# RWKV layer with an int8 product on eight cores: identity products behind the first turn, another order of loads and calls

**Profile.** How to read it: one execution, slowest core, us unless ns; L and a number is a source line. 1 busy time by engine, 2 the same in 40 slices (tenths; PEclk the granted TensorE clock), 3 DMA queues, 4 the chain that set the end, 5 groups by cost and what they waited for, 6 DMA issues and landing times.

```text
span 153.0 us, 2442 instructions; the slowest of 8 cores (141.9 to 153.0 us)
## 1 busy us (share of the span) xinstructions
PE 139.0 (91%) x768; PEld 123.0 (80%) x768; DVE 121.3 (79%) x296; ACT 113.7 (74%) x211; POOL 52.1 (34%) x57
## 2 busy tenths in 40 slices
PE   6619699999979997997899999999999999999991
PEld 6517567888868786875799888899889999999991
DVE  0579799999999999999999969819578584747343
ACT  3260679999999999998899969995374957394510
POOL 2124407756353313561209120091321702330070
PEclk9965999999999999999988888888888888888887
DMA  3799892000000000000000000000001000100101
GB/s 86 182 244 298 257 305 73 0 6 0 0 0 0 0 0 6 0 0 0 0 4 2 0 0 0 4 0 4 0 4 65 4 0 0 69 0 5 68 2 69
DMA packets 6223, 6.72 MB, mean 44 GB/s; under 512 B 577, under 2 KB 5954, under 8 KB 6210
## 3 DMA queue, kind: packets, MB, share of 16 engines
q1 hardware_dynamic: 6066, 6.44, 14.3%
q10 hardware_dynamic: 144, 0.13, 0.3%
HBM read 5.52 MB, written 1.05 MB: 43 GB/s over the span
## 4 chain that ended last, share of the span: by engine, by line
PE 62%; ACT 23%; issue 5%; DVE 4%; DMA 3%; POOL 1%; ACTq 0%; DVEq 0%; POOLq 0%
PE bank L1579 20%; PE bank L1551 17%; PE bank L1407 9%; PE bank L1534 5%; PE bank L1424 5%; ACT xa L434 5%; PE bank L1401 3%; DMA x_all<-in_x 3%; ACT nrm L519 2%; ACT em L441 2%; ACT e L465 2%; ACT ek L454 2%; ACT em L445 2%; ACT e L474 2%; ACT ek L450 2%
## 5 line engine op out<-in xcount | busy, mean ns | idle before, releaser
L323 POOL TENSOR_TENSOR dd<-dd,ls 128x512 f32<-128x512 f32 x8 | 10.2, 1276 | 27.2 <-ACT ls L459 27.2
L1551 PE MATMUL bank<-xck_h,wck_h 128*128 128x256 f32 x64 | 15.3, 324 | 0.0
L1551 PE MATMUL bank<-xck_h,wck_l 128*128 128x256 f32 x64 | 14.0, 305 | 0.0
L1551 PE MATMUL bank<-xck_l,wck_h 128*128 128x256 f32 x64 | 14.0, 305 | 0.0
L1407 PE MATMUL bank<-xk,wk_s 128*128 128x256 f32 x32 | 9.6, 453 | 3.4 <-DVE xk L865 3.1
L329 POOL TENSOR_TENSOR xn_all<-xn_all,x_all 128x512 f32<-128x512 f32 x4 | 5.1, 1279 | 21.8 <-DVE xn_all L843 21.8
L1551 PEld LDWEIGHTS bank<-xck_h,wck_h 128*128 128x128 f32 x64 | 11.7, 220 | 0.3
L434 ACT ACTIVATE xa<-bank,cols_s 128x256 f32<-128x256 f32 x14 | 7.1, 554 | 6.5 <-PE bank L1401 6.5
L928 DVE TENSOR_TENSOR_SCAN aa<-e,aa 128x256 f32<-128x256 f32 x16 | 11.7, 774 | 0.1
L553 ACT ACTIVATE nrm<-bank 128x512 f32<-128x512 f32 x16 | 9.4, 588 | 3.2 <-PE bank L1551 3.2
L1401 PE MATMUL bank<-ident,nrm 128*128 128x128 f32 x48 | 8.0, 294 | 3.8 <-ACT xa L434 2.0
(11 more groups left out here) (167 smaller groups left out, 418.6 us busy)
## 6 DMA issues: line engine op xcount, KB each, us to landing
x_all<-in_x SPq DMA_DIRECT2D x3, 512.0 KB, 10.6
x_all<-in_wck SPq DMA_DIRECT2D x1, 1024.0 KB, 11.0
wcv_s<-in_wcv SPq DMA_DIRECT2D x1, 1024.0 KB, 14.3
out<-xn_all SPq DMA_DIRECT2D x3, 256.0 KB, 2.2
wk_s<-in_wk SPq DMA_DIRECT2D x1, 256.0 KB, 5.0
wv_s<-in_wv SPq DMA_DIRECT2D x1, 256.0 KB, 6.3
x_all<-in_x SPq DMA_DIRECT2D x1, 256.0 KB, 6.7
rhs_s<-in_rhs SPq DMA_DIRECT2D x1, 256.0 KB, 9.2
```

Source lines behind the costliest of these rows:

```text
L323: pool.tensor_tensor(dd[t % RING][:], dd[t % RING][:], ls[:], ALU.subtract).then_inc(dd_ok, 1)
L1551: ins = pe.matmul(hidden_p[n % 2][:, k, :], w[:, g, o:o + P], xx[:, g, :], start=(i == 0), stop=(i == len(terms) - 1))
```

**Old kernel.**

| what | before |
| --- | --- |
| time, median of 3 runs | 155.06 us (154.55 to 155.31) |
| profiled execution, its time | 154.75 us |
| its span, slowest core | 153.0 us |
| spans of cores 0 to 3 | 152.6, 153.0, 152.7, 151.9 us |
| spans of cores 4 to 7 | 143.7, 141.9, 142.8, 141.9 us |
| granted TensorE clock, cores 0 to 3 | 0.885, 0.883, 0.873, 0.896 |
| granted TensorE clock, cores 4 to 7 | 0.963, 0.974, 0.973, 0.988 |
| busy: PE, PEld, DVE, ACT, POOL | 91%, 80%, 79%, 74%, 34% of the span |

**Task.**

```python
xn = _layernorm(x)
# in the attention part (L0_attn_ref), on 4 x 2048 tokens of 256 channels, read as 8 x 1024 in the key and value recurrence
xa = _ln(xn, ln1_g, ln1_b); xp = _shift(xa)
xk = xa * rk + xp * (1.0 - rk)        # xv, xr alike
k, v, r = xk @ Wk.T, xv @ Wv.T, xr @ Wr.T
wkv = _wkv(w, u, k, v)                # recurrence over the tokens with a running maximum
x1 = xn + sigmoid(r) * wkv
xb = _ln(x1, ln2_g, ln2_b); xpb = _shift(xb)
kc = square(relu(mix(xb, xpb, crk) @ Wck.T))
attn = x1 + sigmoid(mix(xb, xpb, crr) @ Wcr.T) * (kc @ Wcv.T)
# int8 product
q_lhs, q_rhs = round(xn / lhs_scale), round(rhs / rhs_scale)
out = xn + attn + (q_lhs @ q_rhs) * lhs_scale * rhs_scale
```

**Change tried.** Eight products of the identity are added behind `turn_1(0)`, written to the same unused place as the 12 of the start. The loads change order, and one load of tiles 2 and 3 becomes two. The call lists of GpSimd, ScalarE, VectorE and TensorE are reordered from start to end; each holds the same calls as before. The diff shows the loads, the new function and the beginnings of the lists; "..." stands for the rest.

```diff
-X_LOADS = [(0, 1), (1, 2), (2, 4), (4, 6), (6, 8)]
+X_LOADS = [(0, 1), (1, 2), (2, 3), (3, 4), (4, 6), (6, 8)]
...
             load(wk_s[:], weights(wk), wk_in)
+            load_x(1)
             load(wv_s[:], weights(wv), wv_in)
-            load_x(1)
             load_x(2)
+            load_x(3)
+            load(h_x[:], x[PRE * W - 1:PRE * W, :], h_in)
+            load(seam_s[:], seam, seam_in)
+            load_x(4)
+            load(wck_land[:], weights(wck), wck_in)
+            load(wr_s[:], weights(wr), wr_in)
+            load_x(5)
+            load(wcv_s[:], weights(wcv), wcv_in)
             load(rhs_s[:], weights(rhs), rhs_in)
-            load(seam_s[:], seam, seam_in)
-            load(h_x[:], x[PRE * W - 1:PRE * W, :], h_in)
-            load(wck_land[:], weights(wck), wck_in)
-            load_x(3)
-            load(wr_s[:], weights(wr), wr_in)
-            load(wcv_s[:], weights(wcv), wcv_in)
             load(wcr_s[:], weights(wcr), wcr_in)
-            load_x(4)
...
             logs_and_exps()
+            mixed_value()
             mixed_key()
-            mixed_value()
             evac_xa(1)
+            rise_0(0)
+            fall_0(0)
+            exp_rise_0(0)
+            exp_fall_0(0)
             evac_xa(2)
-            fall_0(0)
-            rise_0(0)
-            exp_fall_0(0)
-            exp_rise_0(0)
-            wck_to_high(0)
             log_sum(0)
             evac_xa(3)
...
             variances_1(0)
+            norm_1(0)
             first_consts()
-            norm_1(0)
             evac_first()
             stats_1(1)
-            key_in(0)
             moments_1(1)
             variances_1(1)
+            key_in(0)
             value_in(0)
             stats_1(2)
-            norm_1(1)
             moments_1(2)
             variances_1(2)
+            norm_1(1)
...
+            def keep_warm(n):
+
+                for _ in range(n):
+                    pe.matmul(vc_p[:, 0, 0:P], ident[:], ident[:], start=True, stop=True)
...
             turn_1(0)
+            keep_warm(8)
             key(0)
             turn_1(1)
+            value(0)
             turn_1(2)
-            value(0)
+            key(1)
             turn_1(3)
-            key(1)
             key(2)
-            key(3)
             value(1)
             turn_1(4)
-            halo_receptance()
+            key(3)
+            key(4)
             value(2)
             turn_1(5)
-            key(4)
             value(3)
+            halo_receptance()
+            key(5)
             turn_1(6)
...
```

More of the change, by code:

```diff
@@ L341, in _ @@
             root_1(3)
+            root_1(4)
             log_ratio(0)
@@ L345, in _ @@
             wck_to_low(1)
-            root_1(4)
             root_1(5)
             log_ratio(1)
-            wck_to_low(2)
             root_1(6)
@@ L353, in _ @@
             root_1(7)
+            log_ratio(4)
             difference(6)
-            log_ratio(4)
             difference(7)
             halo_root(1)
+            wck_to_low(2)
+            wck_to_low(3)
             log_ratio(5)
-            wck_to_low(3)
-            wcv_to_low(0)
             root_2(0)
@@ L363, in _ @@
             log_ratio(6)
+            wcv_to_low(0)
             wcv_to_low(1)
-            wcv_to_low(2)
             root_2(1)
@@ L368, in _ @@
             log_ratio(7)
+            wcv_to_low(2)
             add_x(0)
@@ L372, in _ @@
             difference_b(2)
+            add_x(1)
             wcv_to_low(3)
-            add_x(1)
-            add_x1(1)
             root_2(3)
@@ L378, in _ @@
             add_x(2)
+            add_x1(1)
             add_x1(2)
@@ L573, in _ @@
             logs_and_exps()
+            mixed_value()
             mixed_key()
-            mixed_value()
             evac_xa(1)
+            rise_0(0)
+            fall_0(0)
+            exp_rise_0(0)
+            exp_fall_0(0)
             evac_xa(2)
-            fall_0(0)
-            rise_0(0)
-            exp_fall_0(0)
-            exp_rise_0(0)
-            wck_to_high(0)
             log_sum(0)
             evac_xa(3)
-            mixed_receptance()
[L586 to L597, removed]
+            wck_to_high(0)
+            rise_0(1)
+            rise(0)
+            fall(0)
+            fall_0(1)
+            inner_norm(0)
+            wck_to_high(1)
+            exp_fall(0)
+            exp_rise(0)
+            exp_rise_0(1)
+            exp_fall_0(1)
+            evac_xa(4)
+            mixed_receptance()
             rise_0(2)
             log_sum(1)
-            inner_norm(1)
+            fall_0(2)
+            exp_rise_0(2)
             exp_fall_0(2)
-            evac_xa(4)
-            exp_rise_0(2)
             fall(1)
@@ L606, in _ @@
             exp_fall(1)
+            log_sum(2)
             exp_rise(1)
-            log_sum(2)
+            inner_norm(1)
+            fall_0(3)
             rise_0(3)
-            fall_0(3)
+            exp_fall_0(3)
             exp_rise_0(3)
-            exp_fall_0(3)
-            inner_norm(2)
             fall(2)
             rise(2)
-            log_sum(3)
             evac_xa(5)
             exp_rise(2)
+            log_sum(3)
+            rise_0(4)
             exp_fall(2)
-            rise_0(4)
             fall_0(4)
@@ L623, in _ @@
             exp_fall_0(4)
-            halo_exps()
-            evac_xa(6)
+            inner_norm(2)
+            rise(3)
             fall(3)
-            rise(3)
             log_sum(4)
             exp_rise(3)
+            halo_exps()
             exp_fall(3)
+            evac_xa(6)
             inner_norm(3)
+            rise(4)
+            rise_0(5)
+            fall(4)
+            exp_rise(4)
             fall_0(5)
[L633 to L638, removed]
+            exp_fall(4)
+            wck_to_high(2)
             evac_xa(7)
-            exp_fall(4)
             exps_and_tanhs()
@@ L643, in _ @@
             gate_u(0)
+            exp_rise_0(5)
+            wcv_to_high(0)
+            exp_fall_0(5)
+            wcv_to_high(1)
             outer_norm(0)
+            wck_to_high(3)
             logs_and_exps()
             log_sum(5)
[L647 to L653, removed]
+            rise_0(6)
             exps_and_tanhs()
             gate_r(1)
+            rise(5)
+            exp_rise(5)
             fall_0(6)
+            fall(5)
+            exp_fall(5)
+            exp_fall_0(6)
+            outer_norm(1)
+            evac_xb(0)
             outer_norm(2)
[L658 to L661, removed]
+            gate_u(1)
             exp_rise_0(6)
-            gate_u(1)
             xck_to_high(0)
@@ L671, in _ @@
             relu(0, 1)
-            wcv_to_high(2)
             square(0, 0)
             square(0, 1)
+            rise_0(7)
+            fall(6)
             rise(6)
-            exps_and_tanhs()
-            gate_r(2)
-            fall(6)
+            fall_0(7)
             exp_rise(6)
             exp_fall(6)
+            exp_fall_0(7)
             relu(0, 2)
+            relu(0, 3)
             square(0, 2)
             evac_xb(1)
-            quant(1)
-            relu(0, 3)
+            exps_and_tanhs()
+            gate_u(2)
             square(0, 3)
[L687 to L690, removed]
+            gate_r(2)
+            wcv_to_high(2)
+            exp_rise_0(7)
             xck_to_high(1)
-            exp_rise_0(7)
-            wcv_to_high(3)
             gate_c(1)
-            quant_whole(1)
             logs_and_exps()
             log_sum(7)
+            quant(1)
+            quant_whole(1)
+            fall(7)
+            rise(7)
+            outer_norm(3)
+            relu(1, 0)
+            exp_rise(7)
+            relu(1, 1)
+            square(1, 0)
+            exp_fall(7)
+            square(1, 1)
             exps_and_tanhs()
             gate_r(3)
[L700 to L707, removed]
             evac_xb(2)
             relu(1, 2)
+            relu(1, 3)
+            gate_u(3)
             square(1, 2)
-            relu(1, 3)
             square(1, 3)
-            gate_u(3)
+            wcv_to_high(3)
             xck_to_high(2)
-            gate_c(2)
-            outer_norm(3)
-            relu(2, 0)
             quant(2)
             quant_whole(2)
+            gate_c(2)
+            relu(2, 0)
             square_high(2, 0)
@@ L727, in _ @@
             square_high(2, 2)
+            square(2, 2)
             xck_to_high(3)
-            square(2, 2)
             relu(2, 3)
-            relu(3, 0)
             square(2, 3)
             square_high(2, 3)
+            relu(3, 0)
             square(3, 0)
+            square_high(3, 0)
             quant(3)
@@ L737, in _ @@
             relu(3, 1)
+            relu(3, 2)
+            square_high(3, 1)
             square(3, 1)
-            square_high(3, 0)
-            square_high(3, 1)
-            relu(3, 2)
+            square(3, 2)
             relu(3, 3)
-            square(3, 2)
             square(3, 3)
@@ L1178, in _ @@
             running_max(0)
```

(203 more changed lines are left out.)

2 lines of the change are left out of this document (removed).

**After the run.** Change in run time: -6.7%.

| what | before | after |
| --- | --- | --- |
| time, median of 6 runs on the same chip | 155.12 us (154.37 to 155.80) | 144.94 us (143.77 to 161.38) |
| ratio after / before, 95% interval | | 0.9328 (0.926 to 0.9396) |
| profiled execution, its time | 154.75 us | 144.61 us |
| its span, slowest core | 153.0 us | 142.9 us |
| spans by core | 151.9 to 153.0 (0 to 3), 141.9 to 143.7 (4 to 7) | 141.6 to 142.9 (all) |

The account below looks back on a forecast made before the run. A start short of TensorE work, then nearly every engine full, was taken as the bound; 1.9 + 1.0 - 0.3 = 2.6 us, less 0.1 for new waits, gave 155.06 - 2.5 = 152.6 us, between 150.4 and 154.9.

Parts of the forecast that it names:

- "faster": Sign of the forecast for the whole kernel: less time than before, 152.6 against 155.06 us, chance 0.77.
- the baseline of the sum: Whole kernel: 155.06 us taken as the time before, from which 2.5 us were subtracted to give 152.6 us.
- a risk on the slow side: Late span: TensorE's clock falls 14 us earlier, costing 3.3 us, plus 1 us of waits: 156.9 us; slower 0.09.
- The second step: Start: eight identity products keep the clock up, key(0) takes 1.9 us less, on the path to ScalarE's first em.
- The third step: Start: fall_0(0) ahead of the third evacuation gains at most 1 us; two VectorE operations before key_in(0) cost some 0.3.
- The load order: Loads: the new order feeds only an early stage, and hidden-layer weights keep their slack; no size given.
- The load of the engines: From 30 us on: ScalarE busy 10.00 of 10 us, VectorE 9.72, TensorE 10.00, so the start's gain carries through.

**Why the prediction was wrong.**

**What the gain is.** The change takes the measured time from 155.12 to 144.94 us because cores 0 to 3 no longer lose clock after 77 us. Before, their granted clock went from 1.00 to 0.81 between 76.7 and 77.7 us, within 0.7 us of the first float32r product of the hidden layer, and stayed there: from that product to the end core 0 took 75.6 us instead of 65.9. Those cores took 152.7 us and the other four, at full clock, 142.4; with the change all eight take 141.6 to 142.9. The kernel before, where no core falls, takes 145.1 to 145.3 us (on each of three chips on which it was run again; on one of them a single execution), so the fall cost about 155.1 - 145.25 = 9.9 us, an estimate across chips; on two chips that showed before in both ways it was 9.1 us (154.4 less 145.3). The work itself gave 145.25 x (1 - 0.9956) = 0.6 us, by the ratio of both kernels at full clock on one chip, 0.9956 (0.9939 to 0.9973). The forecast had the sign right, but by luck: "faster" rested on 2.5 us of work at the start, and the gain came from the clock. It is also not a gain in every execution: two of six of the changed kernel took 161 us, with cores 0 and 1 at 159 us and a mean clock of 0.84.

**The step that failed: the baseline of the sum.** The forecast subtracted 2.5 us from 155.06 us and so carried the clock of 0.81 of before over into the changed kernel; the runs showed 1.00 in its place, worth 9.9 us. The clock stood in the forecast only as a risk on the slow side, that it might fall 14 us earlier, "near 60 us" (the fall of before lies at 77 us, so 60 would be 17 us earlier). That it might not fall at all was not given a chance, although the table of before had the case in it: four cores of the same program at 142 to 144 us. A range that allowed for both clocks had to reach down to 143 us.

**The second step: "key(0) takes 1.9 us less; that term is on the path".** The first half is right: the eight identity products took 1.95 us, the wait fell from 3.13 to 1.34 us, and the first key product took 1.99 instead of 3.78 us. The second half is wrong for the most part. With the products alone the kernel took 154.2 us against 154.4, and the second key product came only 0.4 us sooner. The forecast led the path from the first key product (key(0)) through VectorE's running maximum to ScalarE's first em. But VectorE was busy 3.56 of the 4 us between 10 and 14 us in the same row that showed the clock of 0.50; its statistics and norms stood ahead of the running maximum. These are VectorE's rows with the products alone (core 0), where key(0) ran from 10.43 to 12.42 us:

```profile
12.10 0.72 DVE L812 TENSOR_SCALAR nrm<-x_all,mv,rsq 128x256 f32<-128x256 f32 x2
12.73 0.24 DVE L797 BATCH_NORM_AGGREGATE mv<-st 128x2 f32<-128x6 f32 x2
13.01 0.17 DVE L805 TENSOR_SCALAR pw<-mv 128x2 f32<-128x2 f32 x1
13.09 0.74 DVE L791 BATCH_NORM_STATS2 st<-x_all 128x6 f32<-128x256 f32 x2
13.75 0.40 DVE L960 BATCH_NORM_STATS2 h_st<-h_x 1x6 f32<-1x256 f32 x1
14.08 0.71 DVE L812 TENSOR_SCALAR nrm<-x_all,mv,rsq 128x256 f32<-128x256 f32 x2
14.71 0.23 DVE L797 BATCH_NORM_AGGREGATE mv<-st 128x2 f32<-128x6 f32 x2
14.87 1.35 DVE L894 TENSOR_TENSOR_SCAN mx<-bank,mx,cols_s 128x256 f32<-128x256 f32 x2
```

The running maximum starts 2.4 us after its product is done, with no idle time of VectorE in between. On core 1 of the kernel before, where the product ran at half clock and ended at 15.22 us, it started at 15.88, again straight behind VectorE's own work: the slow product ended inside that time. From the end of xk to the running maximum both cores took 4.5 us. What the products gained went another way, through the transposes behind key(0) and ScalarE's evacuations: the first em started 0.8 us sooner (18.13 and 17.33 us, means over eight cores), and at the first hidden product 0.6 us were left. The means here and below compare traces of different executions, some on different chips.

**The third step: the order at the start, at most 1.0 us, less 0.3 for two VectorE operations ahead of the input of key(0).** Its sign was right. The 0.3 did not show: key(0) started at 10.84 us in the mean before and at 10.75 after. The place of the gain was wrong. The new order brings the second key product from 20.21 to 18.48 us even without the eight products. At the first hidden product 1.2 us of that are left (76.81 to 75.64, means over eight cores, one of which had a fall of the clock at its second key product). But the changed kernel waits 2.4 us before that second key product, and on seven of sixteen cores the clock went to 0.5 there: 3.20 us instead of 1.99, and 76.81 instead of 75.70 us at the hidden layer. Without the eight products the fall came at the first key product on seven of eight cores and at the second on one; with them at the first on none of sixteen and at the second on seven. So the products moved the fall of the clock, on those cores, from a place where VectorE hid most of it to one where it costs 1.1 us. Without them the kernel took 143.5 us and with them 144.7, but on different chips, so that the products cost 1 us in all is not shown.

**The load order** was given no term. The new order of calls with the old loads took 146.9 us at full clock: on the slowest core VectorE waited 2.52 us for the x of tile 4. So the new loads belong to this order.

**The load of the engines.** The forecast took one stretch, 30 to 40 us (ScalarE busy 10.00, VectorE 9.72 of 10 us), for all that follows; between 120 and 140 us they were busy 13.25 and 12.74 of 20. No term of the sum hung on it.

**What keeps the late clock up.** Not the eight products (154.2 us with them alone, 143.5 with all but them). Not the loads (146.9 us with the old ones, no core fallen in four executions). The order of the calls is left, by these three runs on one chip: the kernel before and the one with the products alone had cores at 151 us or more in 12 of 13 executions there, the two with the new order in one of nine (161.1 us, with one pair at 159 us and another at 149 to 150 us). The order alone, with neither the products nor the new loads, was not run there. Within the order the half behind 57 us alone did not do it (a pair of cores at 152 us in 3 of 10 executions, against 8 of 20 of before on the same chip), nor did moving one VectorE scan away from the first float32r product (4 of 11). That the half ahead of 57 us does it, or both together, is only what remains; it was not run where before falls. How an order of calls that ends by 57 us could act at 77 us stays open. The Trainium skill ("TensorE: Matmul & The Clock Gate", Part 1) tells of a limit on peak current that takes a whole die to 13/16 of its clock once three of its cores run dense matmuls. The traces agree in the level, 0.81, and in that cores 0 to 3 all fell. The runs differ in the extent: in executions of before on another chip one pair of cores took 152 us at a mean clock of 0.87 to 0.90 while the other pair of its die stayed at 141 to 144 us. And all eight cores ran the same dense products in the changed kernel and kept 1.00 from 77 us to the end of their work. Here the runs decide: the fall is not certain under this load, and it can take two cores of a die and spare the other two.

**What to carry to other kernels.**

Before a change is costed, look at the granted clock and the span of every core: where cores of the same program differ by 10 us, the time can be that of the clock, and a new order of calls that saves 0.6 us of work can come with 10 us of clock, so give both levels a chance. Run the two kernels on more than one chip before the gain is believed: here it was 6.7% on one chip and 0.4% between executions at full clock on another. A product that runs at half clock is on the path only if the engine that reads it is idle when it ends; here VectorE's list hid most of 1.8 us. Filling one wait with dummy products is worth little while a wait of 2.4 us stands eight microseconds behind it.

**What the runs showed of the hardware.**

- On the eight cores that fell in two traces of two kernels, the fall to 0.81 lay between 0.1 us before and 0.7 us after the core's own first float32r product (product at 76.97 and 76.09 us, fall at 77.7 and 76.6, on two of them), and these cores had run at 1.00 from 20 us on. On the core with the fall at 76.9 us and the product at 77.01 its own float32r product can't be the trigger. On all eight it lay 0.1 to 0.9 us behind the core's four bf16 transposes, which come right ahead. Whether either kind of product, on this core or another of its die, sets the fall off was not tried.
- By their spans, pairs of cores (0 and 1, 2 and 3, 4 and 5, 6 and 7) fall together: in executions of before one, two and three pairs took 151 to 153 us.
- Chips differ: the same kernel before had cores at 151 to 153 us in 8 of 20 executions on one chip, in 6 of 7 on another and in none of 25 on a third, where it took 145.1 us at full clock. On the chip of the first measurement one trace shows the fall, and all six times were 154.4 to 155.8 us. Executions of 159 to 162 us came up with before, with the change and with four of the six other kernels tried.
- At 0.81 the float32r product of 256 columns took 305 to 324 ns against 282 to 288 in the means of the hidden layer's records, which overlap. From start to start it was 132 ns against 120 (77.77 to 78.83 us and 77.84 to 78.80 us, eight products each), 10% more, where the clock alone would give 23%.
